# A decoder block on eight cores: the second layer's key weights in two halves, and waits behind GpSimd's additions

## The chip, the cores and the metric

The program runs on the 8 cores of one Trainium2 chip; each core computes one of the 8 batch entries, with no traffic between cores. The metric is the device time of the slowest core, in microseconds (us), as the median of several executions.

## The reference

One post-norm decoder block, float32, for a batch of 8 with 512 tokens of width 512, 16 heads of 32. Cut to what matters:

```python
q, k, v = x @ Wq + bq, x @ Wk + bk, x @ Wv + bv
scores  = rope(q) @ rope(k).T / sqrt(32)
x = layernorm(x + softmax(scores) @ v @ W0 + b0)          # self-attention
q, k, v = x @ Wq.T, ctx @ Wk.T, ctx @ Wv.T
x = layernorm(x + softmax(q @ k.T / sqrt(32)) @ v @ Wo.T)  # attention to ctx
x = layernorm(x + feed_forward(x))                         # 64 units of 16 inner ones each
```

## The kernel before

**Precision.** Products are made of float32 numbers split in two parts: a rounded high part (`w_hi`, `x_hi`) that ScalarE writes, and the low part `w_lo` = raw − high that GpSimd or VectorE writes. Each projection multiplies high·high, high·low and low·high. A raw weight matrix (1 MB, four tiles k of 128x512) is loaded into the one buffer `raw`, tile by tile rounded by ScalarE (`split_high`, L628, counts `raw_hi`) and subtracted by GpSimd (`split_low`, L470, counts `raw_lo`). `raw` holds in turn v0, k1, ctx, v1 and o1 (the `RAW` table): the values' weights of the first layer, then the key weights, the context, the value and output weights of the second. `load_raw` (L305) on SyncE's queue waits until both counts say that the previous matrix is split.

**Attention.** Heads are taken in 4 groups of 4, in 16 steps: step n is group g = n // 4 and key tile kt = n % 4, with four heads c. TensorE makes a step's four score tiles (L1421) into two alternating banks; ScalarE takes each through the exponential (L725) into one of four probability tiles, used in turn (`p_tile`; the first is `res`); TensorE multiplies the step before by the values (`weighted`, L1325). Maxima come ahead: TensorE makes the scores of head s = n + 6 with keys along the free axis (L1299), VectorE reduces them (L943), TensorE turns a group's maxima, VectorE writes them as two rows (`neg_rows`, L953 and L954), and SyncE copies these into two rows of `q_stack` (`max_rows`, L356). A group's first score matmul waits for its rows (`max_rows_in`).

**Sums.** The softmax sums of a group are made from probability tiles added up per head in `acc`: GpSimd adds kt 0 and 1 (L520), then kt 2 for `pool_heads(g)` = 4, 3, 2, 0 of the heads (L532); VectorE adds kt 2 for the others in step 4g + 3 (`add_third`, L990; one head in group 1) and for group 2 also kt 3 (L1000). TensorE sums `acc` over the partitions one group later (`sum_rest`, L1341); the reciprocal comes from VectorE (L965 to L971); `scale_out` scales the group's output: GpSimd does it for groups 0 and 1 (L504), after its additions of the group that follows. Then ScalarE rounds it (`round_out`, L691): group 0's in step 8, between the third and the fourth exponential. So GpSimd's instructions of group 1 run in this order: four L520, three L532, L504, and two `split_low` of k1 (tiles 2 and 3, L470); tiles 0 and 1 stand behind group 0's additions. Before the first L520 of a group GpSimd waits for `s_full`, the sums of the group before. In group 2 it also waits on `acc_added` behind each of its own additions with c > 1, and behind each L532.

**What sets the order around the change.** All orders are written out by hand. ScalarE rounds a tile of k1 behind steps 4, 5, 6 and 7 (`between_self`). On SyncE's queue: the copies that stack keys and queries of the second half of the heads (`stack_first_keys` L325, `stack_queries` L340, each copy 128 KB from SBUF to SBUF), block 0 of both, `max_rows(SELF, 0)`, nine key copies and three query copies, the bias rows, `max_rows(SELF, 1)`, then the load of k1, six query copies, `max_rows(SELF, 2)`. In step 2, ScalarE's first exponential waits until all key copies have landed (`k_in`, `k_rest_in`), as it overwrites their source. The second layer's attention runs the same code, with two subtractions of `x_lo` by GpSimd (L608) behind each of groups 0 and 1 where the first has its two of k1, and with no load of k1.

The instructions named: L305 `load_raw`, L325, L340, L356 copies of stacked keys, queries and rows of maxima; L470 GpSimd's low part; L504 its scaling; L520, L532 its additions; L628 ScalarE's rounding; L691 its rounding of an output; L725 exponential; L943 maxima; L990, L1000 VectorE's additions; L1299 scores for the maxima; L1341 sums; L1421 scores.

Of the kernel before, what the change touches and what calls it, by code (L numbers as in the profile page):

```python
# [17 lines left out]
KT = D // P  # L18
# [8 lines left out]
ALL_ADDED = 2  # L27
# [101 lines left out]
def decoder(nc, d):  # L129
    with ExitStack() as ctx:  # L130
# [3 lines left out]
        def sem(name):  # L134
            return ctx.enter_context(nc.semaphore(name))
# [64 lines left out]
        x_in, k_raw_in = [sem(f"x_in{k}") for k in range(KT)], [sem(f"k_raw_in{k}") for k in range(KT)]  # L200
        o_raw_in, o0_hi, o0_lo = sem("o_raw_in"), sem("o0_hi"), sem("o0_lo")
        raw_in, q1_raw_in, small_in, bo_in = sem("raw_in"), sem("q1_raw_in"), sem("small_in"), sem("bo_in")
        b_v_in = sem("b_v_in")
        bo_hi, bo_lo, bo_rows_in, zeros_ready = sem("bo_hi"), sem("bo_lo"), sem("bo_rows_in"), sem("zeros_ready")
        q_raw_in = [sem(f"q_raw_in{i}") for i in range(KT)]
# [90 lines left out]
        def _(sp):  # L296
            def load_raw(name, src):

                if RAW[name]:
                    sp.wait_ge(raw_hi, 4 * RAW[name])  # L300
                    sp.wait_ge(raw_lo, 4 * RAW[name])
                else:

                    sp.wait_ge(block_lo["k"][0], 1)
                    sp.wait_ge(block_lo["k"][1], 1)  # L305
                sp.dma_start(raw[:, :, :], src).then_inc(raw_in, 16)

            def stack_keys(layer, blocks):

                sp.wait_ge(unit_split, UNITS + KT if layer else UNITS - 1)  # L310
                hi, lo = parts(layer, "k")
                for a in blocks:
                    for r, part in enumerate((hi, lo, hi)):
                        dst = k_stack[32 * r:32 * r + 32].rearrange("p (h a j) t -> p h a j t", h=2, a=NC)[:, :, a]
                        src = part[32 * a:32 * a + 32].rearrange("p (h j) t -> p h j t", h=2)
                        sp.dma_start(dst.bitcast(F32), src).then_inc(k_in[a], 16)
# [35 lines left out]
            def max_rows(layer, a):  # L352

                sp.wait_ge(negmax_ready, NGRP * layer + a + 1)
                for r in range(2):
                    sp.dma_start(q_stack[96 + r:97 + r, 4 * a:4 * a + 4, :].bitcast(F32),  # L356
                                 neg_rows[:, r, :].bitcast(F32)).then_inc(max_rows_in, 16)
# [35 lines left out]
            stack_queries(SELF, 0, range(FIRST, NC))  # L393
            stack_first_keys(SELF, 1, range(1))
            stack_queries(SELF, 1, range(1))
            max_rows(SELF, 0)
            stack_first_keys(SELF, 1, range(1, NC))
            stack_queries(SELF, 1, range(1, 2))
            sp.wait_ge(bo_hi, 1)
# [1 line left out]
            sp.wait_ge(bo_lo, 1)  # L401
            sp.dma_start(q_stack[99:100, 0, :].bitcast(F32), o_raw[0:1, :]).then_inc(bo_rows_in, 16)
            max_rows(SELF, 1)
            load_raw("k1", d["c_wk"])
            stack_queries(SELF, 1, range(2, NC))
            max_rows(SELF, 2)
            load_raw("ctx", d["ctxT"])
# [44 lines left out]
        def _(pool):  # L452
# [53 lines left out]
            def attention(layer, between):  # L506

                for g in range(NGRP):
                    q = NGRP * layer + g
                    for c in range(NC):  # L510
                        pool.wait_ge(g_evac, GI["score", layer, KT * g + 1, c] + 1)
                        if c == 0 and q == NGRP:

                            for s in q_in[0] + q_in[1]:
                                pool.wait_ge(s, 96)
                            pool.wait_ge(q_first_in, 48)
                        if c == 0 and q > 0:

                            pool.wait_ge(s_full, q)
                        pool.tensor_tensor(acc[:, c], p_tile(layer, KT * g)[:, c], p_tile(layer, KT * g + 1)[:, c],  # L520
                                           ALU.add).then_inc(acc_added, 1)
                        if g == ALL_ADDED and c > 1:

                            pool.wait_ge(acc_added, acc_count(q, 1, c))
                    if g == ALL_ADDED:
                        scale_out(layer, g - 1)
                        if g == ALL_ADDED:
                            pool.wait_ge(o_scaled, q)
                    for c in range(pool_heads(g)):
                        pool.wait_ge(g_evac, GI["score", layer, KT * g + 2, c] + 1)  # L530
                        pool.wait_ge(acc_added, acc_count(q, 1, c))
                        pool.tensor_tensor(acc[:, c], acc[:, c], p_tile(layer, KT * g + 2)[:, c],  # L532
                                           ALU.add).then_inc(acc_added, 1)
                        if g == ALL_ADDED:
                            pool.wait_ge(acc_added, acc_count(q, 2, c))
                    if g == 1:
                        scale_out(layer, 0)
                    between(g)
# [85 lines left out]
        def _(act):  # L624
# [3 lines left out]
                act.activation(dst[:, k], raw[:, k], ACT.Identity).then_inc(raw_hi, 1)  # L628

            def split_tile(name, k):  # L630
                act.wait_ge(raw_in, 16 * (RAW[name] + 1))
                split_high(name, k)

            def split_matrix(name):
# [162 lines left out]

            def between_self(n):

                if 4 <= n < 4 + KT:  # L800
                    split_tile("k1", n - 4)
                if 11 <= n < 11 + KT:
                    split_tile("ctx", n - 11)

# [817 lines left out]
```

## Time and profile before

| | us |
|---|---|
| median of 3 runs (259.43 to 261.2) | 259.55 |
| the profiled execution's own time | 259.65 |
| its span, slowest core (core 5) | 257.9 |
| span of the fastest core (core 6) | 254.3 |

The span of a core is the time from its first to its last instruction in the trace. What lies around it in the profiled execution is 259.65 − 257.9 = 1.75 us. A row of a timeline gives start, length, engine and line, the operation, output and inputs with shape, and in brackets how long the engine had been idle and what released it. A row by stretches gives the stretch, its length, the busy time of TensorE (PE), its weight loads (PEld), VectorE (DVE), ScalarE (ACT) and GpSimd (POOL), the granted clock of TensorE as a share of 2.4 GHz, the busy share of the DMA engines and what they moved in GB/s.

### The profile page before, as it was taken

Reading aid. Unit: us, or ns where it says so; the run is one execution under the profiler, and the core shown is the slowest. Engines: PE = TensorE matmul, PEld = TensorE weight load, DVE = VectorE, ACT = ScalarE, POOL = GpSimd, SP = SyncE. Lnnn points to the kernel's source line nnn. Section 1 sums busy time; section 2 is a strip of 40 time slices with the busy share of each in tenths; the row PEclk is TensorE's granted clock in tenths of the full one; section 3 lists DMA queues with packets and bytes.
Section 4 is the critical chain, followed back from the end, with each engine's and each line's share of the span. In section 5 each row is a group of like instructions: output and inputs, shape, how many; then the busy total and the mean of one; then the engine's idle time right before and its main releaser. Section 6 shows DMA issues by size and latency. Waiting matters only on the chain.

```text
span 257.9 us, 3611 instructions; the slowest of 8 cores (254.3 to 257.9 us)
## 1 busy us (share of the span) xinstructions
PE 240.7 (93%) x1200; PEld 147.7 (57%) x1200; DVE 189.4 (73%) x266; ACT 144.7 (56%) x268; POOL 142.7 (55%) x159
## 2 busy tenths in 40 slices
PE   7999989989969999999999999999999998999991
PEld 7768758644334344344887788754444443548850
DVE  2579899978637989866696148878589899367853
ACT  3555641566466658652587235198577585725623
POOL 2199860739249877450078018119998784507354
PEclk9999999999979999999999999999999999999998
DMA  6997768980640040029539459883000000000004
GB/s 156 318 322 243 167 152 224 237 196 4 180 106 5 0 163 3 3 13 293 208 141 207 101 123 208 190 182 95 3 2 2 1 5 0 0 3 3 0 0 163
DMA packets 12122, 28.50 MB, mean 111 GB/s; under 512 B 4421, under 2 KB 4679, under 8 KB 11208
## 3 DMA queue, kind: packets, MB, share of 16 engines
q1 hardware_dynamic: 12104, 28.28, 41.4%
q8 instruction: 9, 0.15, 0.2%
q14 instruction: 9, 0.07, 0.1%
HBM read 14.44 MB, written 1.05 MB: 60 GB/s over the span
## 4 chain that ended last, share of the span: by engine, by line
PE 62%; DVE 14%; POOL 9%; issue 7%; DMA 4%; ACT 3%; SPq 0%; DVEq 0%; POOLq 0%; ACTq 0%
PE g L1421 10%; PE g L1259 9%; PE x L1299 9%; PE o_acc L1325 7%; PE g L1279 7%; PE x L1380 6%; PE s_acc L1341 4%; DMA raw<-c_wk 4%; DVE acc L1000 2%; PE x L1265 2%; POOL w_lo L470 2%; DVE acc L990 2%; POOL w_lo L592 2%; PE x L1538 2%; DVE neg_max L943 1%
## 5 line engine op out<-in xcount | busy, mean ns | idle before, releaser
L943 DVE TENSOR_REDUCE neg_max<-x 128x2 f32<-128x1024 f32 x64 | 75.5, 1214 | 18.3 <-PE x L1299 18.1
L725 ACT ACTIVATE prob<-g 128x512 f32<-128x512 f32 x112 | 60.9, 596 | 31.1 <-PE g L1421 30.6
L1421 PE MATMUL g<-q_stack,k_stack 98*128 98x512 f32 x128 | 48.0, 444 | 5.0 <-ACT prob L725 2.7
L1421 PEld LDWEIGHTS g<-q_stack,k_stack 98*128 98x128 f32 x128 | 22.0, 190 | 41.2 <-ACT prob L725 25.6
L1299 PE MATMUL x<-k_stack,q_stack 96*128 96x512 f32 x128 | 39.4, 410 | 1.0 <-DMA q_stack<-o_lo 0.6
L520 POOL TENSOR_TENSOR acc<-prob 128x512 f32<-128x512 f32 x16 | 21.5, 1368 | 18.7 <-ACT prob L725 11.4
L1325 PE MATMUL o_acc<-prob,values 128*32 128x512 f32 x224 | 30.2, 612 | 0.2
L1299 PEld LDWEIGHTS x<-k_stack,q_stack 96*128 96x128 f32 x128 | 23.4, 191 | 9.0 <-DVE neg_max L943 2.9
L520 POOL TENSOR_TENSOR acc<-res,prob 128x512 f32<-128x512 f32 x16 | 21.4, 1368 | 11.0 <-PE s_acc L1341 5.7
L532 POOL TENSOR_TENSOR acc<-acc,prob 128x512 f32<-128x512 f32 x18 | 24.0, 1356 | 0.3
L551 POOL TENSOR_TENSOR ln<-bn_mv,eps 128x1 f32<-128x1 f32 x12 | 3.1, 258 | 31.6 <-DVE bn_mv L1034 31.6
L470 POOL TENSOR_TENSOR w_lo<-raw,w_hi 128x512 fp32r<-128x512 f32 x12 | 15.2, 1283 | 9.2 <-ACT w_hi L628 9.1
L1259 PE MATMUL g<-x_hi,w_hi 128*128 128x512 f32 x48 | 19.3, 403 | 0.6 <-POOL w_lo L490 0.6
L1259 PE MATMUL g<-x_hi,w_lo 128*128 128x512 f32 x48 | 18.8, 391 | 0.0
L1259 PE MATMUL g<-x_lo,w_hi 128*128 128x512 f32 x48 | 18.7, 390 | 0.0
L670 ACT ACTIVATE values<-g 128x512 f32<-128x512 f32 x8 | 4.8, 595 | 16.8 <-PE g L1279 16.8
L1279 PE MATMUL g<-w_hi,x_hi 128*128 128x512 f32 x32 | 13.2, 411 | 1.0 <-POOL w_lo L470 1.0
L1380 PE MATMUL x<-w_hi,o_hi 128*128 128x512 f32 x32 | 13.1, 410 | 0.3 <-DVE o_lo L1179 0.3
L1279 PE MATMUL g<-w_hi,x_lo 128*128 128x512 f32 x32 | 12.6, 395 | 0.0
L1279 PE MATMUL g<-w_lo,x_hi 128*128 128x512 f32 x32 | 12.6, 394 | 0.0
L1380 PE MATMUL x<-w_lo,o_hi 128*128 128x512 f32 x32 | 12.6, 392 | 0.0
L1380 PE MATMUL x<-w_hi,o_lo 128*128 128x512 f32 x32 | 12.6, 392 | 0.0
(186 smaller groups left out, 449.8 us busy)
## 6 DMA issues: line engine op xcount, KB each, us to landing
k_stack<-prob SPq DMA_DIRECT2D x42, 128.0 KB, 2.4
q_stack<-o_hi SPq DMA_DIRECT2D x16, 128.0 KB, 5.0
q_stack<-acc SPq DMA_DIRECT2D x14, 128.0 KB, 2.3
prob<-xT SPq DMA_DIRECT2D x4, 256.0 KB, 5.0
prob<-a_wq SPq DMA_DIRECT2D x4, 256.0 KB, 8.3
acc<-rotary SPq DMA_DIRECT2D x2, 512.0 KB, 7.7
res<-rotary SPq DMA_DIRECT2D x2, 512.0 KB, 11.5
raw<-a_wv SPq DMA_DIRECT2D x1, 1024.0 KB, 9.2
```

The lines of the kernel that those rows point to most:

```text
L470: pool.tensor_tensor(w_lo[SLOT[name]][:, k], raw[:, k], w_hi[SLOT[name]][:, k], ALU.subtract).then_inc(raw_lo, 1)
L520: pool.tensor_tensor(acc[:, c], p_tile(layer, KT * g)[:, c], p_tile(layer, KT * g + 1)[:, c], ALU.add).then_inc(acc_added, 1)
L532: pool.tensor_tensor(acc[:, c], acc[:, c], p_tile(layer, KT * g + 2)[:, c], ALU.add).then_inc(acc_added, 1)
L725: act.activation(p_tile(layer, n)[:, c], G[i % NG][:, :], ACT.Exp, scale=SCALE).then_inc(g_evac, 1)
L943: dve.reduce_max(neg_max[:, a % 2, col:col + 2], X[n % NX][:, :].rearrange("p (t k) -> p t k", t=2), AX.X, negate=True).then_inc(x_done, 1)
L1259: one = pe.matmul(out[:, :], w[:, k, ms], x[:, k, :], start=m == 0, stop=m == 3 * KT - 1)
L1279: one = pe.matmul(out[:, :], x[:, k, ts], w[:, k, :], start=n == 0, stop=n == 3 * KT - 1)
L1299: last = pe.matmul(out[:, 512 * t:512 * t + 512], q_stack[0:96, s, q0:q0 + P], k_stack[0:96, s, :], start=True, stop=True)
L1325: last = pe.matmul(O_ACC[32 * c:32 * c + 32, :], values[:, kt, HD * h:HD * h + HD], p_tile(layer, n)[:, c], start=kt == 0, stop=kt == KT - ...
L1341: last = pe.matmul(S_ACC[32 * c:32 * c + 32, :], ones[:, :], src[:, c], start=start, stop=stop, tile_position=(0, 32 * c))
L1380: last = pe.matmul(out, o[:, g, ts], w[:, g, :], start=g == 0 and n == 0, stop=g == NGRP - 1 and n == 2)
L1421: pe.matmul(g_bank(("score", layer, n, c))[:, :], k_stack[0:98, slot, P * kt:P * kt + P], q_stack[0:98, slot, :], start=True, stop=True).t ...
```

## The change

The load of k1 is split into two loads of 512 KB (tiles 0 and 1, tiles 2 and 3), each with a semaphore of its own. The first is issued ahead of the first rows of maxima, the second right behind them, in place of one load behind the second rows. ScalarE rounds the four tiles behind steps 0 to 3 instead of 4 to 7. In group 1 of both attentions GpSimd now waits on `acc_added` behind every one of its additions, first and second. The other loads' counts follow from the removed one.

```diff
+        k1_in = [sem(f"k1_in{h}") for h in range(2)]
...
+            def load_next_keys(h):
+
+                sp.wait_ge(raw_hi, 4 * RAW["k1"])
+                sp.wait_ge(raw_lo, 4 * RAW["k1"])
+                sp.dma_start(raw[:, 2 * h:2 * h + 2, :], d["c_wk"][:, 2 * h:2 * h + 2, :]).then_inc(k1_in[h], 16)
...
             stack_queries(SELF, 1, range(1))
+            load_next_keys(0)
             max_rows(SELF, 0)
+            load_next_keys(1)
             stack_first_keys(SELF, 1, range(1, NC))
...
             max_rows(SELF, 1)
-            load_raw("k1", d["c_wk"])
             stack_queries(SELF, 1, range(2, NC))
...
-                        if g == ALL_ADDED and c > 1:
+                        if g == ALL_ADDED and c > 1 or g == 1:
 
                             pool.wait_ge(acc_added, acc_count(q, 1, c))
...
-                        if g == ALL_ADDED:
+                        if g == ALL_ADDED or g == 1:
                             pool.wait_ge(acc_added, acc_count(q, 2, c))
...
-                act.wait_ge(raw_in, 16 * (RAW[name] + 1))
+                if name == "k1":
+                    act.wait_ge(k1_in[k // 2], 16)
+                else:
+                    act.wait_ge(raw_in, 16 * (RAW[name] + (RAW[name] < RAW["k1"])))
...
-                if 4 <= n < 4 + KT:
-                    split_tile("k1", n - 4)
+                if n < KT:
+                    split_tile("k1", n)
```

## Rows read from the trace of the kernel before

**Rows 1.** The page: busy us (share of the span), instructions

```profile
PE 240.7 (93%) x1200; PEld 147.7 (57%) x1200; DVE 189.4 (73%) x266; ACT 144.7 (56%) x268; POOL 142.7 (55%) x159
```

**Rows 2.** Span and mean granted clock of two cores

```profile
core 5: 257.9 us, clock 0.988
core 6: 254.3 us, clock 0.999
```

**Rows 3.** Critical chain, core 5: start us, us, what

```profile
63.21 9.06 DMA raw<-c_wk
```

**Rows 4.** Timeline, core 5: start us, us, what [idle before <-releaser]

```profile
72.30 0.63 ACT L628 ACTIVATE w_hi<-raw 128x512 fp32r<-128x512 f32 x1 [3.34 <-DMA raw<-c_wk]
...
73.47 0.99 PE L1421 MATMUL g<-q_stack,k_stack 98*128 98x512 f32 x2 [2.44 <-ACT prob L725]
...
78.31 0.73 PE L1421 MATMUL g<-q_stack,k_stack 98*128 98x512 f32 x2
```

**Rows 5.** Timeline, core 6, the same matmuls of steps 5 and 6

```profile
69.94 0.77 PE L1421 MATMUL g<-q_stack,k_stack 98*128 98x512 f32 x2
...
73.04 0.73 PE L1421 MATMUL g<-q_stack,k_stack 98*128 98x512 f32 x2
```

**Rows 6.** Core 5 by stretches: length, busy, clock, DMA share, GB/s

```profile
74.00:78.00 4.00, 4.00 (x15) 2.01 (x15) 2.72 (x3) 2.69 (x5) 2.60 (x3) 0.57 0.02 5
```

**Rows 7.** Timeline, core 6: first attention's start, steps 7 to 9, mark

```profile
50.81 0.39 PE L1421 MATMUL g<-q_stack,k_stack 98*128 98x512 f32 x1
...
82.07 1.29 POOL L504 TENSOR_TENSOR inv_sum<-o_raw,inv_sum 128x512 f32<-128x512 f32 x1
...
83.30 2.52 POOL L470 TENSOR_TENSOR w_lo<-raw,w_hi 128x512 fp32r<-128x512 f32 x2
...
80.56 5.80 DVE L990 TENSOR_TENSOR acc<-acc,prob 128x512 f32<-128x512 f32 x1
...
83.39 0.72 ACT L691 ACTIVATE o_hi<-inv_sum,b_v 128x512 fp32r<-128x512 f32 x1 [1.73 <-POOL inv_sum L504]
...
84.65 0.50 PE L1421 MATMUL g<-q_stack,k_stack 98*128 98x512 f32 x1 [2.23 <-ACT res L725]
...
102.18 1.06 PE L1341 MATMUL s_acc<-acc,ones 128*32 128x512 f32 x8 [0.26 <-DVE acc L1000]
```

**Rows 8.** Timeline, core 5, second attention, same places

```profile
167.32 0.88 PE L1421 MATMUL g<-q_stack,k_stack 98*128 98x512 f32 x2
...
196.78 2.53 DVE L990 TENSOR_TENSOR acc<-acc,prob 128x512 f32<-128x512 f32 x1
...
198.94 0.49 PE L1421 MATMUL g<-q_stack,k_stack 98*128 98x512 f32 x1 [0.30 <-ACT prob L725]
...
215.19 1.06 PE L1341 MATMUL s_acc<-acc,ones 128*32 128x512 f32 x8 [0.84 <-DVE acc L1000]
```

**Rows 9.** Core 5, DMA issues at 48.0 and 53.6 us: KB, us to landing

```profile
q_stack<-neg_rows SPq DMA_DIRECT2D x1, 8.0 KB, 4.2
...
k_stack<-prob SPq DMA_DIRECT2D x2, 128.0 KB, 3.1
```

**Rows 10.** Core 5 by stretches, before and at the attention's start

```profile
42.00:44.00 2.00, 2.00 (x10) 1.64 (x9) 2.00 (x2) 0.51 (x1) 0.00 (x0) 1.00 1.00 350
...
46.00:50.00 4.00, 4.00 (x18) 2.73 (x17) 3.60 (x6) 2.13 (x5) 4.00 (x4) 1.00 1.03 237
```

**Rows 11.** Timeline, core 5: first score matmul, first exponential of step 2

```profile
52.26 0.70 PE L1421 MATMUL g<-q_stack,k_stack 98*128 98x512 f32 x2 [1.13 <-issue]
...
58.54 1.09 ACT L725 ACTIVATE prob<-g 128x512 f32<-128x512 f32 x2 [0.40 <-PE g L1421]
```

**Rows 12.** Timeline, core 5, GpSimd's first additions, groups 1 and 2

```profile
76.92 5.00 POOL L520 TENSOR_TENSOR acc<-res,prob 128x512 f32<-128x512 f32 x4
...
91.28 5.12 POOL L520 TENSOR_TENSOR acc<-res,prob 128x512 f32<-128x512 f32 x4 [1.93 <-PE s_acc L1341]
```

**Rows 13.** Timeline, core 5: the mark in the first attention

```profile
105.67 1.07 PE L1341 MATMUL s_acc<-acc,ones 128*32 128x512 f32 x8 [0.23 <-DVE acc L1000]
```

## The prediction

> **What bounds the kernel now.** I read the page first: TensorE is busy for 93% of the span [rows 1], so what can be gained is its idle time and its time at the low clock. The spans by core come next, because the slowest of eight cores is what counts: core 5 needs 257.9 us, core 6 254.3 us [rows 2]. They run the same program, so the 3.6 us between them are stalls that core 6 lacks.
>
> The critical chain of core 5 shows one: the load of k1 is on it for 9.06 us [rows 3]. The timeline shows what it holds up. ScalarE, which rounds tile 0 behind step 4, has been idle for 3.34 us when the load lands; the exponentials of step 5 stand behind that rounding, and TensorE is idle for 2.44 us [rows 4]. Soon after, the granted clock is 0.57 over four microseconds, so mostly the lower of the two levels, 1.2 GHz [rows 6]. From step 5's second pair of score matmuls to step 6's, core 5 takes 78.31 − 73.47 = 4.84 us [rows 4] and core 6, without a stall before it, 73.04 − 69.94 = 3.10 us [rows 5]: the low clock costs 1.7 us more.
>
> Core 6 has another stall, and it is the one to look at, because it is what remains when the first goes. ScalarE waits 1.73 us in step 8 for GpSimd's scaling (L504), TensorE then 2.23 us for the exponential behind it [rows 7]. GpSimd is late because two `split_low` of k1 waited in front of its group 1. VectorE's addition L990 takes 5.80 us there, from 80.56 to 86.36, while GpSimd works on without a pause until 83.30 + 2.52 = 85.82 [rows 7]. TensorE's sums of `acc` wait for it.
>
> The second attention is the same code without this load and with low parts that never hold GpSimd up. L990 takes 2.53 us and TensorE waits 0.30 us at the same place [rows 8]. That is my picture of the first attention after the change.
>
> For the sum I cut the span at two points: the first score matmul of the first attention (the start), and the sums matmul that ends a wait for L1000 in step 13 (the mark). From start to mark core 6 takes 102.18 − 50.81 = 51.4 us [rows 7], core 5 105.67 − 52.26 = 53.4 us [rows 11, 13], the second attention 215.19 − 167.32 = 47.9 us [rows 8]. Behind the mark nothing differs: 257.9 − 105.67 = 152.2 us on core 5, 254.3 − 102.18 = 152.1 us on core 6 [rows 2, 7, 13]. So the whole change is judged ahead of the mark.
>
> **The change part by part.** *Earlier load and rounding (gain).* The halves are asked for some 15 us before the old load was, the waits for v0's split are long met, and the rounding behind steps 0 to 3 costs the same four 0.63 us as behind steps 4 to 7. In those steps ScalarE has idle time in every step, 0.40 us ahead of step 2 for example [rows 11], and on core 6 the step with a rounding in it still takes 3.10 us [rows 5], so I cost the move itself at nothing; were that cover gone it would be at most 4 x 0.63 = 2.5 us. What goes is the stall of 2.44 us with its clock on core 5, and on every core GpSimd's delay: its first two low parts then lie in the gap behind group 0, and it can start group 1 when the sums of group 0 are out. Late next is VectorE: L990 still meets L504 and the last two low parts without a pause between them.
>
> From start to mark this leaves 51.4 − 2.2 = 49.2 us if I only take core 6's gap out, and 47.9 us if it becomes the second attention. I take the middle, 48.5 us.
>
> *Waits behind GpSimd's additions (nearly nothing).* Group 1 gets seven of them in each attention. Group 2's four first additions, with two such waits, take 5.12 us, group 1's without them 5.00 us [rows 12]: 0.06 us for a wait, 0.4 us for seven. Behind them stand L504, for which ScalarE would wait, two low parts and the next group's additions. In the second attention the place has room, as ScalarE takes what L504 made without a stall of more than TensorE's 0.30 us [rows 8], so I cost them at 0; with no cover they are 0.4 us in each attention. They may also gain, as each is a pause in which VectorE's L990 could come in; in the second attention that ends at L990's own 2.53 us, of which TensorE shows only 0.30 us [rows 8]. I take 0 between −0.5 and +0.8.
>
> The Trainium skill (SBUF — State Buffer, Who interferes with whom) says that a VectorE instruction with two SBUF inputs and a GpSimd instruction that reads SBUF exclude each other, and that the loser waits until the first is finished. By that rule L990 would wait for one GpSimd instruction, with waits behind it or not; the trace speaks against it, since its 5.80 us span several. The first of the smaller rivals below is what the rule would give.
>
> *The load in front of the first rows of maxima (loss).* SyncE's copies move in the order of issue as far as these rows show: on core 5 the rows of maxima, 8 KB, take 4.2 us to land [rows 9], because key and query copies lie ahead of them and the DMA engines are full (share 1.03) at 237 GB/s [rows 10]. They land at about 48.0 + 4.2 = 52.2 us, and the first score matmul starts at 52.26 after 1.13 us of idle time [rows 11]. So on this core the first attention starts when the rows land, and half of k1, 524 KB, is now put ahead of them. At 350 GB/s, the rate of a stretch with HBM traffic, that is 1.5 us, at 237 GB/s 2.2 us [rows 10]. I take 1.8 us: start at 54.1 us. On a core like 6, where TensorE goes straight on at 50.81 [rows 7], the rows have slack to lose.
>
> TensorE is then idle for 1.1 + 1.8 = 2.9 us ahead of the start, more than the 2.44 us after which the clock fell. A fall costs 1.7 us as above; but in step 0 TensorE waits for ScalarE's four exponentials anyway, so about half of it is hidden. I take 0.9 us between 0 and 1.7.
>
> *Key copies behind both halves (loss, hidden).* The last of the nine key copies is issued at 53.6 us and lands after 3.1 us, at 56.7 [rows 9]; with two halves ahead, 3.6 us later, at 60.3. ScalarE's first exponential of step 2, which waits for it, starts at 58.54 [rows 11] and moves with the start to 60.3. That is no wait at 1.8 us a half, and 0.4 us at 2.2 us a half. The query copies and bias rows behind are needed two steps later still, and the second rows of maxima no longer have a load behind them that their queries share.
>
> **The sum**, for a core whose queue is as late as core 5's: start 54.1, low clock 0.9, start to mark 48.5, rest 152.2, together 255.7 us. Around the span lie 1.75 us: 257.45 us against the profiled execution's 259.65. The median of the runs is 0.1 us below that execution, so I say 257.4 us, a gain of 0.8%. The gross gain on this core is 53.4 − 48.5 = 4.9 us; 2.7 us of it are given back at the start.
>
> **The rivals.** *No core is late.* The queues of core 6 let the rows land ahead of need; if all cores are like that, the latest start is where core 5's idle time begins, 52.26 − 1.13 = 51.1 [rows 11]; with 48.5, 152.2 and 1.75 that gives 253.6 us, and 254.6 us with 1 us of waiting for key copies, which the earlier start needs earlier. For: most of the time lost on core 5 comes from its queue alone. Against: the slowest of eight counts, and two more loads crowd the same microseconds on all of them.
>
> *The halves are slow (slower than before).* The load of k1 took 9.06 us for 1 MB [rows 3]. If each half takes half of that, 4.5 us, out of the queue, the start is at 52.26 + 4.5 = 56.8, the last key copy lands at 56.7 + 9.0 = 65.7 against a need at 58.54 + 4.5 = 63.0 (wait 2.7), the clock costs its 1.7 and start to mark is 49.2: 56.8 + 2.7 + 1.7 + 49.2 + 152.2 + 1.75 = 264.4 us, slower by 1.9%. It decides from where these losses exceed the 4.9 us that the stalls give. For: that load's own row, with both cores of a pair loading at once. Against: the rates in [rows 10], taken while a load shares the queue.
>
> *The stall in step 8 stays.* If L504 waits for something else, or GpSimd with its waits is as late as today, TensorE keeps the 2.2 us: 259.6 us, no change. Against it: the second attention, same order, 0.30 us [rows 8].
>
> *L990 waits for one instruction alone.* Then VectorE is done some 2 us sooner in step 8, and TensorE's maxima scores behind it have 0.5 us less to wait: 256.9 us.
>
> **How the numbers follow.** Chances: forecast 0.45, with its own range of 256.2 to 258.8; no core late 0.27 (253.6 to 256.2); slow halves 0.13 (259 to 264.4); stall stays 0.08; L990 freed 0.07. The range is 254.6 to 260.4 us: it leaves out the best part of "no core late" (0.07) and most of the slow halves (0.11). A measurement of this kernel tells about 1% from no change, that is 256.95 and 262.15 us. Faster by over 1%: all of "no core late", 0.12 of the forecast, 0.04 of the last: 0.43. Slower by over 1%: half of the slow halves and a little: 0.07. Within 1%: 0.50.
>
> **What would show it right or wrong.** Right: no idle time of ScalarE for a load of k1; L504 out before ScalarE asks for it in step 8, and TensorE's gap of 2.2 us gone on every core; start to mark near 48.5 us and mark to end 152.2 us; L990 still over 2 us. On the slowest core the rows of maxima land late, with TensorE idle for over 2 us ahead of the first score matmul and a low clock behind. Wrong: a wait for key copies at step 2 that exceeds 1 us, roundings that stretch steps 0 to 3, a start that is early on all cores, or a stretch from mark to end that differs.

## The result and the profile after

The median went from 260.14 us to 259.55 us (20 runs each); the ratio is 0.9963, interval 0.9945 to 0.9981. The kernel is 0.4% faster, where 0.8% was forecast. The ratio is not the quotient of the medians: it is taken without the executions (one of the kernel before, two of the changed one, at 276 us and more) in which half of the chip ran at a lower clock. The profiled execution of the changed kernel took 260.03 us; its slowest core is now core 2. The page's busy times, and spans and clocks of four cores:

```profile
PE 241.3 (93%) x1200; PEld 149.4 (58%) x1200; DVE 184.3 (71%) x266; ACT 144.9 (56%) x268; POOL 145.2 (56%) x159
```

```profile
core 0: 254.1 us, clock 0.999
...
core 2: 258.2 us, clock 0.985
core 3: 253.1 us, clock 0.999
core 4: 255.9 us, clock 0.980
```

VectorE is busy for 5 us less than in [rows 1] and GpSimd for 2.5 us more, mostly by the waits: the kernel before with the waits alone (waits_only below) has 184.2 and 145.0 us. TensorE is as busy as before. The spread among cores has even grown: 5.1 us here. The critical chain of core 2 has a new piece where that of core 5 had the load of k1 [rows 3]:

```profile
54.56 7.45 DMA k_stack<-prob
```

It is the last of the nine key copies. The timeline of core 2 shows what waits for it, from the start to the mark:

```profile
51.32 0.39 PE L1432 MATMUL g<-q_stack,k_stack 98*128 98x512 f32 x1
...
62.19 1.09 ACT L736 ACTIVATE prob<-g 128x512 f32<-128x512 f32 x2 [4.07 <-DMA k_stack<-prob]
...
62.84 1.28 PE L1432 MATMUL g<-q_stack,k_stack 98*128 98x512 f32 x2 [3.69 <-ACT prob L736]
...
89.86 0.49 PE L1432 MATMUL g<-q_stack,k_stack 98*128 98x512 f32 x1 [0.38 <-ACT res L736]
...
106.10 1.07 PE L1352 MATMUL s_acc<-acc,ones 128*32 128x512 f32 x8 [0.24 <-DVE acc L1011]
```

The old stall in step 5 is gone (ScalarE waits for no load of k1 on any core), and the gap in step 8 is 0.38 us where core 6 had 2.23 us [rows 7]; it is 0.38 to 0.41 us on all eight cores. (In the kernel before six cores had a gap of 2.0 to 2.3 us there; cores 5 and 7, which lost 2.44 us each in step 5, had only 0.4 us.) But step 2's first exponential waits 4.07 us for key copies. TensorE loses 3.69 us there and then its clock (rows by stretches, core 2):

```profile
64.00:68.00 4.00, 4.00 (x16) 1.79 (x14) 2.74 (x4) 2.36 (x5) 4.00 (x5) 0.50 0.03 6
...
48.00:54.00 6.00, 5.54 (x22) 3.53 (x21) 5.64 (x6) 2.27 (x5) 0.82 (x1) 1.00 0.58 124
```

A clock of 0.50 is 1.2 GHz for four microseconds on end. The second row bears on the copies' lateness: between 48 and 54 us, with the second half in flight, this core's DMA engines move only 124 GB/s, far below the 237 and 350 GB/s by which I had priced a half [rows 10]. They are not full either: their share is 0.58, and it is 0.05 from 49.0 to 50.5 us, right after the half was issued. Why they move so little was not tested. That half took 6.9 us to land:

```profile
raw<-c_wk SPq DMA_DIRECT2D x1, 512.0 KB, 6.9
```

Core 2 did not start late. Cores 0, 4 and 7 did, at 53.26, 53.42 and 53.08 us, as forecast for a core with a late queue. Core 4's timeline with its start and its first exponential of step 2, then its stretch behind the start:

```profile
53.42 0.70 PE L1432 MATMUL g<-q_stack,k_stack 98*128 98x512 f32 x2 [2.08 <-issue]
...
62.27 1.08 ACT L736 ACTIVATE prob<-g 128x512 f32<-128x512 f32 x2 [0.47 <-PE g L1432]
```

```profile
56.00:60.00 4.00, 4.00 (x14) 1.38 (x13) 1.23 (x1) 2.10 (x5) 2.08 (x2) 0.50 0.91 222
```

It pays with 2.08 us of idle time and the low clock, but its step 2 waits for no copy: ScalarE waits for TensorE there, and the last key copy had landed at 60.4 us. All eight cores of this one execution (us; the wait is that of ScalarE for key copies in step 2):

| core | 0 | 1 | 2 | 3 | 4 | 5 | 6 | 7 |
|---|---|---|---|---|---|---|---|---|
| start | 53.3 | 51.7 | 51.3 | 51.6 | 53.4 | 51.9 | 51.0 | 53.1 |
| wait in step 2 | 1.0 | 2.8 | 4.1 | 1.6 | 0 | 1.6 | 2.4 | 0.5 |
| start to mark | 48.7 | 53.4 | 54.8 | 49.4 | 50.3 | 51.1 | 52.0 | 49.5 |

Read across: start to mark is longest where the wait is longest (cores 2, 1 and 6). The rest goes with the clock: cores 3 and 5 wait 1.6 us each and take 49.4 us at a mean clock of 0.999 and 51.1 us at 0.991. Mark to end is 152.1 to 152.2 us everywhere, as in the kernel before. Averaged over cores, start to mark fell from 53.1 to 51.2 us, and the start moved from 51.1 to 52.2 us. That is the result in this execution: 1.9 us gained, 1.1 us given back, and a slowest core that is the one worst hit by the wait. Which core is slowest changes from execution to execution.

Why an early core is hit shows on SyncE's queue. Core 6 of the kernel before, then core 2 of the changed one:

```profile
43.06 0.59 SPq L340 DMA_DIRECT2D q_stack<-o_lo  x1
47.22 1.16 SPq L356 DMA_DIRECT2D q_stack<-neg_rows  x2
48.42 6.36 SPq L325 DMA_DIRECT2D k_stack<-prob  x9
```

```profile
44.35 0.53 SPq L313 DMA_DIRECT2D raw<-c_wk  x1
47.72 1.15 SPq L363 DMA_DIRECT2D q_stack<-neg_rows  x2
48.97 0.53 SPq L313 DMA_DIRECT2D raw<-c_wk  x1
49.54 5.60 SPq L332 DMA_DIRECT2D k_stack<-prob  x9
```

SyncE issues nothing from 43.65 to 47.22 us, because the rows of maxima wait for VectorE. The queue behind it runs dry on an early core (core 6 before, by stretches; core 5's share was 1.03 [rows 10]):

```profile
46.00:50.00 4.00, 4.00 (x18) 2.75 (x17) 3.60 (x7) 0.53 (x1) 1.97 (x2) 1.00 0.27 63
```

The first half is issued into that hole (at 43.4 to 44.5 us on five cores; on cores 0, 4 and 7 only at 45.5 to 46.2 us, and those are the three that start late) and costs an early core little. The second is issued behind the rows, where the key copies follow at once, and they pay in full.

The other thing to see is VectorE's addition, L1001 now. Core 2, first attention with GpSimd's rows around it, then the second attention:

```profile
87.62 1.02 DVE L1001 TENSOR_TENSOR acc<-acc,prob 128x512 f32<-128x512 f32 x1
...
197.16 0.87 DVE L1001 TENSOR_TENSOR acc<-acc,prob 128x512 f32<-128x512 f32 x1
...
82.72 4.01 POOL L540 TENSOR_TENSOR acc<-acc,prob 128x512 f32<-128x512 f32 x3
86.81 1.29 POOL L512 TENSOR_TENSOR inv_sum<-o_raw,inv_sum 128x512 f32<-128x512 f32 x1
88.05 3.43 POOL L478 TENSOR_TENSOR w_lo<-raw,w_hi 128x512 fp32r<-128x512 f32 x2
```

It took 5.80 us on core 6 [rows 7] and 2.53 us in the second attention [rows 8]; now it takes 1.02 and 0.87 us, although GpSimd works on beside it, and GpSimd's two low parts take 3.43 us where they took 2.52 [rows 7]. Two causes are mixed in this; no_waits below takes them apart.

### The profile page after: what moved, and what is told of

Its sections match the earlier page's. It is cut to its first block, busy times and chain, and to the rows that moved or that the text cites. A ratio compares the mean times of both kernels' runs of the same rounds, so it can differ in the third digit from the quotient of the medians.

```text
span 258.2 us, 3619 instructions; the slowest of 8 cores (253.1 to 258.2 us)
## 1 busy us (share of the span) xinstructions
PE 241.3 (93%) x1200; PEld 149.4 (58%) x1200; DVE 184.3 (71%) x266; ACT 144.9 (56%) x268; POOL 145.2 (56%) x159
## 4 chain that ended last, share of the span: by engine, by line
PE 66%; DVE 12%; POOL 7%; issue 5%; DMA 3%; ACT 3%; SPq 2%; DVEq 0%; ACTq 0%; POOLq 0%
PE g L1432 12%; PE x L1310 10%; PE o_acc L1336 10%; PE g L1270 8%; PE g L1290 6%; PE x L1391 6%; PE s_acc L1352 6%; DMA k_stack<-prob 3%; PE x L1276 3%; DVE acc L1011 2%; SPq L332 2%; POOL w_lo L600 2%; PE x L1549 2%; POOL inv_sum L512 1%; PE x L1536 1%
## 5 line engine op out<-in xcount | busy, mean ns | idle before, releaser
L1432 PE MATMUL g<-q_stack,k_stack 98*128 98x512 f32 x128 | 48.7, 450 | 5.3 <-ACT prob L736 4.0
L478 POOL TENSOR_TENSOR w_lo<-raw,w_hi 128x512 fp32r<-128x512 f32 x12 | 16.1, 1360 | 0.6 <-ACT w_hi L636 0.6
```

The source lines that it names most:

```text
L478: pool.tensor_tensor(w_lo[SLOT[name]][:, k], raw[:, k], w_hi[SLOT[name]][:, k], ALU.subtract).then_inc(raw_lo, 1)
L1432: pe.matmul(g_bank(("score", layer, n, c))[:, :], k_stack[0:98, slot, P * kt:P * kt + P], q_stack[0:98, slot, :], start=True, stop=True).t ...
```

## The experiments

My theory once the result was known: the second half, ahead of the key copies, makes them late; the first half only shifts starts; the waits are worth nothing. Rivals: the waits cost the missing gain; the first half does. Each kernel was compared with the kernel before on the same chip; the experiments ran on three chips, so two of their ratios are compared only by way of the kernel before. Rows and waits by core are those of one profiled execution each. Cores mean is the mean span over cores and runs; the kernel before has 256.4 to 256.6 us there.

| kernel | ratio to before, interval | cores mean |
|---|---|---|
| waits_only | 1.0027 [1.0001, 1.0053] | 257.4 |
| no_waits | 0.9933 [0.9907, 0.9959] | 255.1 |
| second_behind | 0.9936 [0.9914, 0.9957] | 253.9 |
| second_behind_late | 0.9927 [0.9906, 0.9947] | 253.4 |
| late_no_waits | 0.9915 [0.9883, 0.9947] | 253.5 |
| one_wait | 0.9907 [0.9873, 0.9941] | 253.4 |
| both_behind | 0.9914 [0.9877, 0.9952] | 254.1 |
| both_last | 1.0016 [0.9993, 1.0039] | 257.2 |
| maxima_first | 1.0060 [1.0039, 1.0082] | 258.1 |
| rows_first_late | 0.9984 [0.9965, 1.0003] | 255.3 |
| interleaved | 0.9989 [0.9965, 1.0012] | 254.9 |
| interleaved_early | 0.9935 [0.9902, 0.9968] | 254.7 |
| the changed kernel | 0.9963 [0.9945, 0.9981] | 255.3 |

**waits_only**: the kernel before with the new waits alone.

```diff
-                        if g == ALL_ADDED and c > 1:
+                        if g == ALL_ADDED and c > 1 or g == 1:
...
-                        if g == ALL_ADDED:
+                        if g == ALL_ADDED or g == 1:
```

> The kernel before with only GpSimd's waits of group 1 added; the load of k1 and its rounding stay as they were. Theory A (the waits open the shared port to VectorE's addition, the load's move costs time in the key copies): VectorE's addition of group 1 falls from 5.8 us to about 1 us in the first attention and from 2.5 us to about 0.9 us in the second; TensorE's gap of 2.2 us in step 8, which comes from the scaling of the output that GpSimd makes late, stays within 0.5 us; the time is 0.2 to 0.8 us below the kernel before. Rival (the waits only cost): the addition stays at 2.5 us or more and the time is 0 to 0.8 us above.

Slower instead, by 0 to 0.5%. VectorE's addition did fall, to 1.2 to 1.3 us, and brought nothing. Core 4 before, then with the waits, GpSimd's group 1:

```profile
73.87 5.04 POOL L520 TENSOR_TENSOR acc<-res,prob 128x512 f32<-128x512 f32 x4
78.83 3.80 POOL L532 TENSOR_TENSOR acc<-acc,prob 128x512 f32<-128x512 f32 x3
82.56 1.30 POOL L504 TENSOR_TENSOR inv_sum<-o_raw,inv_sum 128x512 f32<-128x512 f32 x1
```

```profile
74.12 5.36 POOL L520 TENSOR_TENSOR acc<-res,prob 128x512 f32<-128x512 f32 x4
79.56 4.32 POOL L532 TENSOR_TENSOR acc<-acc,prob 128x512 f32<-128x512 f32 x3
83.96 1.26 POOL L504 TENSOR_TENSOR inv_sum<-o_raw,inv_sum 128x512 f32<-128x512 f32 x1
...
86.52 0.79 PE L1421 MATMUL g<-q_stack,k_stack 98*128 98x512 f32 x1 [3.15 <-ACT res L725]
```

From the first addition to L504 it takes 83.96 − 74.12 = 9.84 us against 82.56 − 73.87 = 8.69. Of these 1.15 us some 0.3 us are not the waits' own: VectorE's addition comes in among the three L532 (4.32 us, and 4.00 us on core 5, where it comes later and the whole takes 9.52 us). That leaves some 0.85 us for seven waits, 0.12 us each. TensorE's gap in step 8 grows to 3.15 us (2.10 us on this core before), although L990 takes 1.3 us only. So GpSimd's L504 sets this gap, and L990's length is not on the path.

**no_waits**: the changed kernel without the new waits.

```diff
-                        if g == ALL_ADDED and c > 1 or g == 1:
+                        if g == ALL_ADDED and c > 1:
...
-                        if g == ALL_ADDED or g == 1:
+                        if g == ALL_ADDED:
```

> The changed kernel without GpSimd's waits of group 1. Theory A: the wait for key copies ahead of step 2 stays (1 to 4 us on most cores), VectorE's addition of group 1 is back over 3 us in the first attention, and the time lies 0.3 to 1.0 us above the changed kernel, so about equal to the kernel before. Rival (the waits are worth nothing): same time as the changed kernel within 0.3 us.

Not slower: 0.9933 against 0.9963, with intervals that overlap, so theory A's 0.3 to 1.0 us above the changed kernel missed. L1001 is back at 2.64 to 2.69 us (not over 3), the gap of step 8 stays at 0.38 to 0.40 us, and the step 2 waits stay (none on one core, 1.2 to 3.7 us on seven). The waits are not the gain. That they cost a little is not excluded: the difference of the ratios is 0.3%, uncertain by about as much, and the cores' mean is 0.2 us lower without them here, 0.1 us higher in the pair late_no_waits and second_behind_late.

What sets L1001's length without waits can be read off here. Core 2:

```profile
84.02 2.64 DVE L1001 TENSOR_TENSOR acc<-acc,prob 128x512 f32<-128x512 f32 x1
```

It ends at 86.66 us; GpSimd, which works from 73.65 us on without a pause, ends its last low part at 86.11 us. In the kernel before the two ends were 86.36 and 85.82 us on core 6 [rows 7]. In each of the eight kernels without waits in group 1, the kernel before among them, and on each of the eight cores, the addition ends 0.54 to 0.56 us behind the last of these low parts. So its length there says only how long before the end of GpSimd's unbroken row of instructions VectorE asked: 5.8 us where GpSimd started late (2.96 us on core 7 of the kernel before, where VectorE was late too), 2.7 us where it started early. Only with the waits does VectorE come in between.

**second_behind**: the second half behind the nine key copies.

```diff
             load_next_keys(0)
             max_rows(SELF, 0)
-            load_next_keys(1)
             stack_first_keys(SELF, 1, range(1, NC))
+            load_next_keys(1)
```

> The changed kernel with the second half of k1 loaded behind the nine key copies instead of ahead of them; rounding behind steps 0 to 3 as in the change. Theory A (the gain went into key copies that land late): ScalarE's wait for key copies ahead of step 2 goes from up to 4.1 us to under 1 us, and the slowest core gains 1.5 to 3 us over the changed kernel unless the second half lands later than the end of step 2, in which case ScalarE waits for it there by up to 2 us. Rival (the rows of maxima that land late at the start cost the gain): the start stays as late as in the changed kernel, and the time moves by less than 0.5 us.

No core waits for a key copy any more, and the cores' mean falls by 1.4 us. But the metric gains less (0.9936 against 0.9963, intervals overlap, where I expected 1.5 to 3 us), as some core still starts late: here the rival, the late rows of maxima, has its part. Core 5:

```profile
54.44 1.19 PE L1432 MATMUL g<-q_stack,k_stack 98*128 98x512 f32 x2 [3.15 <-issue]
```

ScalarE waits 0.8 to 1.6 us for the second half on cores 3, 4 and 7 (load to landing 6.7 us on core 5). Core 5's span, 258.0 us, also holds 153.9 us from mark to end, 1.7 us more than elsewhere; a core of maxima_first and one of interleaved are like it (153.8 and 154.5 us), and the cause was not looked for.

**second_behind_late**: the same, with tiles 2 and 3 rounded behind steps 4 and 5.

```diff
-                if n < KT:
+                if n < 2:
                     split_tile("k1", n)
+                if 4 <= n < 6:
+                    split_tile("k1", n - 2)
```

> As the kernel with the second half behind the key copies, and its two tiles rounded behind steps 4 and 5 instead of 2 and 3, so that its landing can hold nothing up. Theory A: 2 to 3.5 us below the kernel before (256.5 to 258), with the wait ahead of step 2 under 1 us. Rival (late rows of maxima): within 0.5 us of the changed kernel.

The ratio is 0.9927, 1.9 us below the kernel before (I had expected 2 to 3.5): with the wait in step 2 gone and the landing of the second half covered, the gain is 0.7%, close to the 0.8% that I had forecast for the change. Start to mark is 47.8 us on four cores: the second attention's 47.9 us, the lower end of my two. What is left sits at the start and in the low clock behind it (core 1: start 54.06 us after 2.9 us idle, then 50.5 us to the mark).

**late_no_waits** and **one_wait**: second_behind_late without the new waits, and with one, behind the last addition of group 1. The second one's edit:

```diff
-                        if g == ALL_ADDED and c > 1 or g == 1:
+                        if g == ALL_ADDED and c > 1:
...
-                        if g == ALL_ADDED or g == 1:
+                        if g == ALL_ADDED or g == 1 and c == 2:
```

> The kernel with the second half behind the key copies, its tiles rounded behind steps 4 and 5, now without GpSimd's waits of group 1. Theory A1 (the waits cost GpSimd time that shows only where GpSimd is late; here it is early): same time as with the waits within 0.5 us, start to mark 48.0 to 48.8 us instead of 47.8, VectorE's addition 2.7 us instead of 1.0. Rival A2 (the waits cost everywhere, as the pair changed kernel and changed kernel without waits suggests): 0.6 to 1 us faster than with the waits.

> As the kernel with the second half behind and late rounding, with a single GpSimd wait in group 1, behind its last addition, in place of seven. Theory P1 (a satisfied wait on its own completed addition drains GpSimd's queue, and the scaling behind it is then followed by a pause in which VectorE takes the port): VectorE's addition takes about 1.0 us as with seven waits. Rival P2 (the seven waits only move GpSimd later against VectorE): it takes 2 us or more. Time within 0.5 us of the kernel with seven waits either way.

Both like their parent within the intervals. VectorE's addition takes 2.65 to 2.69 us with no wait and 1.51 to 1.58 us with one, neither the 1.0 us of P1 nor the 2 us of P2; core 5 for example:

```profile
86.88 1.58 DVE L1003 TENSOR_TENSOR acc<-acc,prob 128x512 f32<-128x512 f32 x1
```

**both_behind** and **both_last**: both halves behind the key copies, or behind the query copies and bias rows too; rounding behind steps 2 to 5, or 3 to 6; no new waits. The first one's edit:

```diff
-            load_next_keys(0)
             max_rows(SELF, 0)
-            load_next_keys(1)
             stack_first_keys(SELF, 1, range(1, NC))
+            load_next_keys(0)
+            load_next_keys(1)
```

> Both halves of k1 behind the nine key copies, with nothing ahead of the first rows of maxima, rounding behind steps 2 to 5, no GpSimd waits. Theory B (two prices remain at the start: rows of maxima behind the first half, key copies behind the second): the first attention starts at 50.5 to 52.3 us on every core, no wait ahead of step 2 over 0.6 us, and the time is 3.5 to 5 us below the kernel before (255 to 256.5) unless query copies behind the halves land after step 4 asks for them, which would show as a wait of TensorE for a DMA in step 4. Rival (the loss at the start comes from a late queue that is there anyway): within 1 us of the kernel with the second half behind.

> Both halves behind the key copies, the query copies and the bias rows, rounding behind steps 3 to 6, no GpSimd waits. Theory B: as the kernel with both halves behind the key copies, with no query copy late; the price is ScalarE waiting up to 1.5 us for the first half in step 3 and GpSimd's first low parts 0.5 to 1 us late for group 1; time 255 to 257. Rival: the load lands as late as in the kernel before, the stalls of 2.4 us and 2.2 us are back on some cores, and the time is within 1 us of before.

Theory B missed in both: the first is some 2.2 us below the kernel before, not 3.5 to 5, and the second level with it. Seven of eight starts of both_behind are at 50.8 to 51.5 us, and no core has idle time ahead of its start, so the late starts are the first half's doing. Now step 4 pays: its first score matmul waits for the second rows of maxima, which stand behind the halves. The gap is 1.6 to 2.3 us on six cores of both_behind; it is 1.6 us and more on all eight of both_last, most on core 0:

```profile
69.34 1.22 PE L1432 MATMUL g<-q_stack,k_stack 98*128 98x512 f32 x2 [5.40 <-DMA q_stack<-neg_rows]
```

**maxima_first**: the changed kernel with the rows ahead of both halves. This tests the price of the place in the queue.

```diff
-            load_next_keys(0)
             max_rows(SELF, 0)
+            load_next_keys(0)
             load_next_keys(1)
```

> The changed kernel with one line moved: the first rows of maxima ahead of the first half load instead of behind it (the second half stays behind them, ahead of the nine key copies). Theory A (each half takes its place in one queue: whatever stands behind it lands later): the first attention starts between 50.8 and 52.3 us on all cores with under 1.2 us of idle time ahead of it, against 53.1 to 53.4 us and 1.6 to 2.1 us on cores 0, 4 and 7 of the changed kernel; the key copies land when they did, so ScalarE waits for them 1.5 to 4.5 us in step 2 on nearly all cores, those that started late before among them. In time that is a trade: slowest span 256.5 to 259, ratio to before 0.988 to 1.000. Rival B (the late starts come from the key and query copies of the first half, not from the half load): starts stay near 53.3 us on some cores with over 1.5 us of idle time. Rival C (the copies' landing depends on the rows' place too): no step 2 wait over 1 us.

Starts are at 50.7 to 52.6 us, with at most 0.77 us idle, and all eight cores wait in step 2, 3.0 to 4.6 us. Slower than before by 0.6%, more than theory A allowed (up to 1.000), though its starts and waits came as it said. Core 5's queue, wait and DMA share:

```profile
47.43 1.14 SPq L363 DMA_DIRECT2D q_stack<-neg_rows  x2
48.66 0.98 SPq L313 DMA_DIRECT2D raw<-c_wk  x2
49.70 5.93 SPq L332 DMA_DIRECT2D k_stack<-prob  x9
...
62.61 1.08 ACT L736 ACTIVATE prob<-g 128x512 f32<-128x512 f32 x2 [4.46 <-DMA k_stack<-prob]
```

```profile
46.00:50.00 4.00, 4.00 (x18) 2.72 (x17) 3.60 (x6) 0.60 (x1) 2.17 (x2) 1.00 0.15 25
```

The hole ahead of the rows is left empty (share 0.15), and both halves stand right ahead of the key copies. Rivals B and C of its expectation are out.

**rows_first_late**: late_no_waits with the first half behind the rows.

```diff
-            load_next_keys(0)
             max_rows(SELF, 0)
+            load_next_keys(0)
             stack_first_keys(SELF, 1, range(1, NC))
```

> Version with the second half behind the nine key copies, its two tiles rounded behind steps 4 and 5, and no waits of GpSimd in group 1; here the first rows of maxima also stand ahead of the first half, which stands ahead of the key copies alone. Theory A: no start is later than 52.3 us; one half (512 KB) ahead of the key copies makes ScalarE wait 0 to 1.5 us in step 2; the slowest span is 254 to 256 us and the ratio to before 0.982 to 0.991, below that of the version with the half ahead of the rows (0.9915). Rival B (some core always starts late, whatever stands ahead of the rows): slowest span 255.5 to 257, ratio 0.990 to 0.993, with a start over 53 us. Rival D (the half's price is paid in full at step 2 instead of at the start): step 2 waits of 2 us and more, ratio 0.990 to 0.995.

A miss for my theory, and rival D's mechanism, with a ratio (0.9984) above even D's range: one half between rows and key copies costs 1.5 to 3.7 us in step 2 on all cores, 2.65 us in the mean; both cost 4.0 us (maxima_first). The same half ahead of the rows costs step 2 nothing (late_no_waits) and nothing at the start of four cores: cores 3, 5, 6 and 7 there start at 50.9 to 51.4 us without idle time. The other four pay at the start (cores 0, 1 and 2 at 53.5 to 53.8 us after 2.1 to 2.6 us of idle time). Core 5's queue in late_no_waits:

```profile
43.46 0.51 SPq L313 DMA_DIRECT2D raw<-c_wk  x1
47.34 1.14 SPq L363 DMA_DIRECT2D q_stack<-neg_rows  x2
48.52 6.55 SPq L332 DMA_DIRECT2D k_stack<-prob  x9
```

So it isn't the order alone: on this core the half is issued 5.3 us earlier (43.46 against 48.75 us), in time that little else uses.

The landing of the last key copy, as a mean over the cores, sums this up: 57.1 us in the kernel before, 57.6 us with the first half ahead of the rows alone (late_no_waits), 60.6 us with one half between rows and copies (rows_first_late), 60.6 us in the changed kernel, 61.9 us with both halves between (maxima_first).

**interleaved** and **interleaved_early**: the first half behind the key copies, the second behind the query copy and the bias rows; rounding behind steps 3 to 6, or 2, 3, 5 and 6; no new waits.

```diff
-            load_next_keys(0)
             max_rows(SELF, 0)
-            load_next_keys(1)
             stack_first_keys(SELF, 1, range(1, NC))
+            load_next_keys(0)
...
+            load_next_keys(1)
             max_rows(SELF, 1)
```

> Rows of maxima first, then the nine key copies, half 0, the query copy and bias rows, half 1; the four tiles rounded behind steps 3, 4, 5 and 6; no waits of GpSimd in group 1. Theory A: nothing that is needed early stands behind a load, so starts are at 50.8 to 52.3 us, ScalarE waits for no key copy in step 2; GpSimd's last two low parts come before its group 1 on cores where half 1 lands by about 66 us; wait for a half under 1.5 us; slowest span 254 to 256.5, ratio 0.983 to 0.992. Rival E (the query copies for step 4 behind half 0 are late, as with both halves behind the key copies): gaps of 1.5 to 2.3 us at 62 to 68 us, slowest span 256.5 to 258, ratio 0.990 to 0.996. Rival F (rounding as late as step 6 pushes GpSimd's group 1 back): a gap over 1 us ahead of step 8 or 9.

> As the interleaved version, with the four tiles rounded behind steps 2, 3, 5 and 6. Theory A: half 0 is issued at about 54 us behind the key copies and lands after 5 to 7 us, at 59 to 61 us, when step 2 is being made: ScalarE waits 0 to 1 us for it; the low part of tile 1 is then out before GpSimd's group 0. Slowest span 254 to 257, within 0.5 us of the interleaved version. Rival E: gaps at 62 to 68 us as there. Rival G (half 0 lands as late as 62 us on some core): ScalarE waits over 1.5 us for it, and the version is 1 to 2 us slower than the interleaved one.

Starts are early (52.3 us at most) and no step 2 waits for copies, as theory A had it; but rival E's gap is there on five cores of interleaved (1.5 to 3.2 us) and seven of interleaved_early (0.9 to 2.4 us), by another cause than I wrote: not query copies, but the second rows, behind the second half. Interleaved's ratio, 0.9989, lies above the ranges of theory A and rival E. Core 5 of interleaved:

```profile
60.67 0.35 SPq L313 DMA_DIRECT2D raw<-c_wk  x1
61.75 1.14 SPq L363 DMA_DIRECT2D q_stack<-neg_rows  x2
...
67.89 1.22 PE L1432 MATMUL g<-q_stack,k_stack 98*128 98x512 f32 x2 [3.12 <-DMA q_stack<-neg_rows]
```

The best versions are one_wait, late_no_waits and both_behind, at ratios of 0.991: about 2.3 us below the kernel before, and below the changed kernel too (not run side by side); the intervals of second_behind_late, no_waits and others overlap with theirs. What bounds one_wait and late_no_waits is the start on whichever core's queue is late, up to 55.26 us after 3.78 us of idle time on core 5 of one_wait. Why the queue is late on some cores and not on others lies ahead of the change, and I did not look for its cause.

## Why the prediction was wrong

The sign and the mechanism of the gain were right, its size was not, and the slowest core is of another kind than I said.

- *The step that failed: "Key copies behind both halves (loss, hidden)".* I put it at 0 us, and at 0.4 us for a half of 2.2 us. It measured 0 to 4.1 us of ScalarE's time, over 1 us on six cores, and on core 2 it is 3.69 us of TensorE plus the low clock. How far the copies are delayed I had right, by luck: 3.6 us for two halves against a mean of 3.5 us, but not in equal parts. The half ahead of the rows delays them by some 0.4 us (late_no_waits), the half right ahead of them by about 3 us, and by 3.5 us where it stands alone (rows_first_late), twice my 1.8. What was wrong is the cover. I computed the step for a late core, whose need moves with its start; an early core keeps its need (58.1 us on core 2, 62.19 − 4.07) and has no such cover, and I never worked the step out for one. The trace of the kernel before showed it: on core 1 ScalarE already waited for a key copy in step 2 (total, times and longest, us):

```profile
ACT prob L725 <- DMA k_stack<-prob: 0.5, 1, 0.5
```

With 3.6 us more that is a wait of 4.1 us, as long as the worst that was measured. The rival "slow halves" had the right mechanism (a wait of 2.7 us in step 2) at the wrong start (56.8 us). second_behind and second_behind_late, which remove the wait and lower the cores' mean by 1.4 and 1.9 us, and maxima_first, which brings it to every core, show the cause for the cores' mean. For the slowest core it is shown less sharply: with the wait gone (second_behind) a late start takes its place, and the time falls clearly, by some 0.4%, only with the later rounding as well (second_behind_late).
- *Earlier load and rounding.* As said: no wait for k1, the step 8 gap gone. That gap was not on every core, as I had written: cores 5 and 7 lacked it. Start to mark on a core hardly disturbed was 48.7 us (core 0) against my 48.5.
- *The load ahead of the first rows.* On the late cores the start was 53.1 to 53.4 us, not 54.1, after 1.6 to 2.1 us of idle time, not 2.9. The clock fell on cores 4 (0.50) and 7, and not on core 0, whose mean is 0.999. Core 4's own sum, 53.42 + 50.3 + 152.2 = 255.9 us, meets my forecast for a late core (255.7 us), but by two errors that cancel: the start is 0.7 us earlier, and from start to mark it takes 0.9 us more than my 48.5 + 0.9. And it isn't the slowest.
- *Waits.* In time they are within my −0.5 to +0.8 us as far as measured (0.7 us in waits_only, interval 0 to 1.4 us), but seven take some 0.85 us, not 0.4 us: the comparison of two groups of additions [rows 12] was too coarse. "L990 still over 2 us" was wrong: 1.02 us. That shortening was worth nothing, as waits_only and no_waits show, for L504 and not L990 sets the gap of step 8.
- *"No core is late".* Not so; three were.
- *Mark to end.* 152.1 to 152.2 us, as said.

The SBUF rule that I had weighed (the Trainium skill, SBUF — State Buffer, Who interferes with whom) says that a VectorE instruction with two SBUF inputs and a GpSimd instruction that reads SBUF exclude each other. The runs bear out the contention, but without semaphore waits VectorE did not get its turn after one GpSimd instruction: its addition ended 0.55 us behind the last of them, after 5.80 or 2.65 us. With the waits it took 1.0 us, and GpSimd's own low parts then lengthened from 2.52 to 3.43 us.

## What to carry to other kernels

When a transfer is moved ahead in a queue, work out the need of everything behind it on the core with the least slack, not only on the core that is slowest today: removing one stall makes another kind of core the slowest. Look for the stretch in which the issuing engine waits and the DMA share drops (0.27 here), and put the transfer there: half of k1 issued ahead of the rows' wait was free on an early core, and cost 1.5 to 3.7 us when issued behind it. It is not free on a core whose queue is late: there TensorE was idle for 1.6 to 2.1 us at the start, and for up to 3.8 us in one_wait. The Trainium skill (DMA: Bandwidth & Descriptors, Queues, rings and completion order) says that each DMA engine takes a ring's descriptors in order; the runs agree: the last of the key copies right behind a half landed 3.5 us later (rows_first_late).

## What the hardware showed that I had not expected

- In the eight kernels without semaphore waits in group 1, VectorE's addition from two SBUF inputs never came in between GpSimd's instructions: on every core it ended 0.54 to 0.56 us behind the last of them, whether it had begun 2.6 or 5.8 us before. With GpSimd waiting behind each of its additions it took 1.0 us; with one such wait, ahead of L504, 1.5 us. Why a wait lets VectorE in was not tested further.
- A 512 KB load from HBM, issued with key copies behind it, landed after 5.4 to 6.9 us on the eight cores, and the DMA engines of core 2 moved 124 GB/s meanwhile at a busy share of 0.58, against 237 to 350 GB/s in the stretches read before.
- Idle time of about 2 us ahead of the first score matmul brought the low clock on core 4 (2.08 us) and not on core 0 (1.89 us). The length of the idle time alone does not tell them apart: 1.56 us brought it on core 7 of the same execution, and 2.10 us did not on core 2 of late_no_waits.
